# Last batch: node scores from rows not yet normalised, normalisation behind the routing

## The diff under test

For the last batch only, TensorE transposes the rows of X, not those of XS, as soon as both halves of X are written, and forms raw scores x . w. VectorE has, in between, root and mean: it copies the transposed half after step 4 of the norm (`X2T_STEP = 5`), does steps 5 to 16, then writes into SC the part that does not need the scores, -mean * r * sum(w) + b (`score_shift`), and with one operation per tile SC = raw * r + SC. The four row normalisations come behind the routing. The sums of the node weights, on all partitions, come from two matmuls with a matrix of ones, done once with the node scores of batch 2 and copied to `node_sum`. The matrix of ones is a memset of GpSimd at the start. On TensorE, `rank(0)` now stands behind the node scores; `hold(18)` and `hold(2)` are replaced by `hold(4)` and `hold(3)`.

```diff
+            link(nc.gpsimd.memset(ones32[:, :], 1.0))
             const(nc.gpsimd.memset(onesb[:, :], 1.0))
...
             def second_norm_pe(b):
-                pe.wait_ge(xn_ready, XN2_TURN(b))
+                if b == B - 1:
+                    pe.wait_ge(a_free, turn["o", b, 0] + 1)
+                    pe.wait_ge(d_free, turn["o", b, 1] + 1)
+                else:
+                    pe.wait_ge(xn_ready, XN2_TURN(b))
+                rows_of = X if b == B - 1 else XS
                 for k in range(KT):
-                    transposes(("x2t", b, k), [XS[:, TB * b + t, P * k:P * (k + 1)] for t in range(TB)])
+                    transposes(("x2t", b, k), [rows_of[:, TB * b + t, P * k:P * (k + 1)] for t in range(TB)])
...
+                if b == B - 2:
+                    for k in range(KT):
+                        last = nc.tensor.matmul(ps[:, w * TB:w * (TB + 1)], ones32[:, :], NODET[:, k, :],
                                                 start=(k == 0), stop=(k == KT - 1))
...
             project_o(B - 1)
+            hold(4)
+            second_norm_pe(B - 1)
+            hold(3)
+            node_scores_pe(B - 1)
...
             rank(0)
-            hold(18)
-            second_norm_pe(B - 1)
-            hold(2)
-            node_scores_pe(B - 1)
             pe.wait_ge(sel_ready, 2)
...
             def evac_scores(b):
                 w = SETS * NODES
                 dve.wait_ge(d_full, turn["n", b, 0] + 1)
+                if b == B - 2:
+                    nc.vector.tensor_copy(node_sum[:, :], ps_d[:, w * TB:w * (TB + 1)])
                 for t in range(TB):
-                    last = nc.vector.tensor_tensor(SC[:, TB * b + t, :], ps_d[:, w * t:w * (t + 1)], nbb[:, :], ALU.add)
+                    n = TB * b + t
+                    if b == B - 1:
+                        last = nc.vector.scalar_tensor_tensor(
+                            out=SC[:, n, :], in0=ps_d[:, w * t:w * (t + 1)], scalar=y0[:, n:n + 1], in1=SC[:, n, :],
+                            op0=ALU.mult, op1=ALU.add)
+                    else:
+                        last = nc.vector.tensor_tensor(SC[:, n, :], ps_d[:, w * t:w * (t + 1)], nbb[:, :], ALU.add)
                 last.then_inc(d_free, 1)
+
+            def score_shift(b):
+
+                lo, hi = TB * b, TB * (b + 1)
+                link(nc.vector.scalar_tensor_tensor(out=shift[:, :], in0=mv[:, lo:hi, 0], scalar=-1.0, in1=y0[:, lo:hi],
+                                                    op0=ALU.mult, op1=ALU.mult))
+                for t in range(TB):
+                    last = nc.vector.scalar_tensor_tensor(out=SC[:, lo + t, :], in0=node_sum[:, :], scalar=shift[:, t:t + 1],
+                                                          in1=nbb[:, :], op0=ALU.mult, op1=ALU.add)
+                link(last)
...
-            for step in range(1, LN_STEPS + TB):
+            for step in range(1, X2T_STEP):
                 second_norm(B - 1, step)
             evac(("x2t", B - 1, 1), copy(XT[:, 1, :], ps_d[:, :]))
+            for step in range(X2T_STEP, LN_STEPS):
+                second_norm(B - 1, step)
+            score_shift(B - 1)
             evac_scores(B - 1)
             for step in range(ROUTE_STEPS + TB):
                 route(T - TB, T, step)
+            for step in range(LN_STEPS, LN_STEPS + TB):
+                second_norm(B - 1, step)
```

More of the change, by code:

```diff
@@ L65 @@
 X2T_LATE, NODE_LATE = 0, 2
+X2T_STEP = 5
 LN_PER_UNIT = 2
@@ L114, in build @@
         onesb = sb("onesb", [P, P], BF16)
+        ones32 = sb("ones32", [P, P])
+        node_sum = sb("node_sum", [P, SETS * NODES])
+        shift = sb("shift", [P, TB])
         iota_row = sb("iota_row", [P, P])
@@ L888, in node_scores_pe @@
                         last = nc.tensor.matmul(ps[:, w * t:w * (t + 1)], XT[:, k, P * t:P * (t + 1)], NODET[:, k, :],
+                                                start=(k == 0), stop=(k == KT - 1))
+                if b == B - 2:
+                    for k in range(KT):
+                        last = nc.tensor.matmul(ps[:, w * TB:w * (TB + 1)], ones32[:, :], NODET[:, k, :],
                                                 start=(k == 0), stop=(k == KT - 1))
```

## What the kernel has to compute

```python
x = x + tanh(g_xattn) * xattn(ctx, layernorm(x), ...)
xn = layernorm(x)                       # (x - mean) / sqrt(var + eps), no gain or bias
for _ in range(4):                      # for each of the trees q, k, v
    score = einsum('nd,nd->n', xn, node_w[cur]) + node_b[cur]
    cur = 2 * cur + 1 + (score >= 0)
leaf = cur - 15
out = relu(xn @ w1[leaf] + b1[leaf]) @ w2[leaf] + b2[leaf]
x = x + tanh(g_ffn) * softmax(q @ k.T / 16) @ v
```

## Where the time went without the edit

| | us |
|---|---|
| median of 3 timed runs | 562.97 (562.13 to 563.65) |
| profiled execution | 561.54 |
| its span | 559.4 |
| TensorE busy (matmuls) | 453.9 |
| VectorE busy | 345.1 |
| ScalarE busy | 202.9 |
| GpSimd busy | 139.6 |

### Profiler output for the unedited kernel

One profiled execution on the slowest core, in us unless ns is written; L12 is line 12 of the kernel. 1 busy time (PEld: TensorE's weight loads), 2 busy tenths in 40 slices (PEclk: granted clock), 3 DMA queues, 4 the chain that ended last, 5 costly groups with the idle time before them and its releaser, 6 DMA issues.

```text
span 559.4 us, 9566 instructions
## 1 busy us (share of the span) xinstructions
PE 453.9 (81%) x2907; PEld 277.9 (50%) x2907; DVE 345.1 (62%) x1093; ACT 202.9 (36%) x420; POOL 139.6 (25%) x165
## 2 busy tenths in 40 slices
PE   3658859979889698889988872049898898989998
PEld 2243334434554245535454451038686685657766
DVE  4836487788667885597748567305656656644442
ACT  3200214446344253355635600004444353343332
POOL 8400330050002500000000002756255444575000
PEclk9877797999999798999989996569999999999999
DMA  8662195032900219000700198556785875644001
GB/s 251 167 192 62 39 226 114 3 115 83 183 1 29 86 41 188 1 3 2 222 5 4 34 179 167 192 181 198 236 264 181 232 230 180 202 129 121 32 28 57
DMA packets 60744, 68.00 MB, mean 122 GB/s; under 512 B 6039, under 2 KB 56020, under 8 KB 60692
## 3 DMA queue, kind: packets, MB, share of 16 engines
q1 hardware_dynamic: 54615, 54.24, 35.9%
q0 software_dynamic: 5152, 12.95, 7.6%
q10 hardware_dynamic: 928, 0.20, 0.2%
HBM read 40.20 MB, written 26.87 MB: 120 GB/s over the span
## 4 chain that ended last, share of the span: by engine, by line
PE 59%; DVE 22%; issue 6%; DMA 5%; POOL 3%; DVEq 1%; ACT 1%; ACTq 1%; SPq 0%; POOLq 0%
PE ps_exp L822 5%; PE ps_pv L839 5%; PE ps_max L800 5%; PE ps_max L1031 4%; PE ps_exp L1013 4%; DVE ps_max L1201 4%; PE ps_a L1044 3%; PE ps_max L1060 3%; PE ps_d L1044 3%; POOL xs_dram L538 3%; PE ps_d L760 3%; PE ps_a L1082 3%; PE ps_d L1082 2%; DMA QK<-MT 2%; PE ps_d L735 2%
## 5 line engine op out<-in xcount | busy, mean ns | idle before, releaser
L650 ACT ACTIVATE PT<-ps_exp 128x512 f32<-128x512 f32 (+1 forms) x176 | 94.3, 558 | 134.3 <-PE ps_exp L827 133.3
L1201 DVE CUSTOM_DVE_ANT_0 ps_max<-ps_max,maskw 128x384 f32<-128x384 f32 (+1 forms) x128 | 79.6, 635 | 41.0 <-PE ps_max L800 39.1
L538 POOL DMA_INDIRECT xs_dram<-XS,POSI x48 | 46.7, 974 | 190.2 <-DVE POSI L1431 155.6
L800 PE MATMUL ps_max<-QK 96*128 96x128 bf16 (+3 forms) x256 | 67.3, 316 | 19.3 <-DVE MX L1201 13.7
L822 PE MATMUL ps_exp<-QK 99*128 99x512 bf16 (+3 forms) x256 | 66.1, 312 | 3.6 <-DMA QK<-MT 3.6
L706 ACT ACTIVATE PT<-ps_max,B1T 64x128 f32<-64x128 f32 x93 | 33.7, 363 | 48.3 <-PE ps_max L1031 41.1
L1013 PE MATMUL ps_exp<-ident,Q 128*128 128x128 f32 x192 | 27.4, 288 | 28.5 <-DMA Q<-xs_dram 28.5
L839 PE MATMUL ps_pv<-PT,VA 128*32 128x128 f32 (+3 forms) x512 | 49.2, 460 | 0.0
L1204 DVE TENSOR_REDUCE MX<-ps_max 128x2 f32<-128x512 f32 (+1 forms) x48 | 32.5, 688 | 21.2 <-PE ps_max L804 21.1
L822 PEld LDWEIGHTS ps_exp<-QK 99*128 99x128 bf16 x256 | 24.1, 101 | 41.8 <-ACT PT L650 15.9
L800 PEld LDWEIGHTS ps_max<-QK 96*128 96x128 bf16 x256 | 22.2, 101 | 44.4 <-DVE MX L1201 22.1
(11 more groups left out here) (194 smaller groups left out, 804.2 us busy)
## 6 DMA issues: line engine op xcount, KB each, us to landing
ys_dram<-PARTS SPq DMA_DIRECT2D x45, 256.0 KB, 3.0
QK<-parts_dram SPq DMA_DIRECT2D x36, 256.0 KB, 7.1
parts_dram<-PARTS SPq DMA_DIRECT2D x16, 384.0 KB, 2.6
Q<-xs_dram SPq DMA_DIRECT2D x24, 256.0 KB, 3.5
QK<-parts_dram SPq DMA_DIRECT2D x24, 128.0 KB, 2.7
X<-in_x_dram SPq DMA_DIRECT2D x4, 512.0 KB, 9.3
out_dram<-X SPq DMA_DIRECT2D x16, 128.0 KB, 1.7
XS<-in_ctx_dram SPq DMA_DIRECT2D x3, 512.0 KB, 6.5
```

Source lines behind the costliest of these rows:

```text
L538: nc.gpsimd.indirect_dma_start(out=xs_dram[s][:, :], out_offset=bass.IndirectOffsetOnAxis(ap=POSI[:, c:c + 1], axis=0), in_=XS[:, t, :], i ...
L650: nc.scalar.activation(PT[:, grp % 2, heads[0]:heads[-1] + 1, START[j]:START[j] + w], ps_exp[:, k % EXP_BANKS, 0:w * len(heads)].rearrange ...
L800: last = nc.tensor.matmul(ps[:, a, :], q_of(b, HG * hg + h, ROWS, P * i, P * (i + 1)), k_of(b, HG * hg + h, ROWS, 0, w), start=(a == 0), s ...
L1201: nc.vector.tensor_tensor_reduce(scores, scores, maskw[:, S - w:S], 1.0, LOWEST, ALU.add, ALU.max, MX[:, b % 2, hg, i, heads[0]:heads[0] + ...
```

## Forecast, written ahead of the run

A chain of waits alternating between VectorE and TensorE, from last attention to leaf phase, was taken as the bound. Gains 3.82 - 0.44 - 0.25 = 3.1 us, from 562.97, gave 559.8 us, range 557.8 to 562.2.

## Measured

The edit saved 0.69% of the run time.

| | before | after |
|---|---|---|
| median, us (22 runs each) | 562.31 (559.31 to 566.42) | 558.97 (556.30 to 561.94) |
| ratio after / before | | 0.9931, 95% interval 0.9914 to 0.9949 |
| profiled execution | 561.54 | 558.47 |
| its span | 559.4 | 556.7 |

A forecast was written before the change was run, and what follows sets the result against it.

The forecast's parts named there:

- Transposes: Last batch, TensorE: start 0.04 us after the last X addition; four fillers ahead cost nothing or 0.05 us.
- The copy: VectorE's copy of the transposed half: waits for nothing, starts at 330.18, takes 0.70 us; node scores follow from 331.01.
- VectorE was the bound: Last batch's seam: scores ready 1.1 us before VectorE finishes its shift, so VectorE sets the pace, not TensorE.
- The new operations on 45 columns: VectorE, shift and final scores: four scale-and-add operations take 0.60 us, between 0.47 and 0.98; two such groups.
- Gain at the threshold: Start of the last batch's routing: 334.68 instead of 338.50, a gain of 3.82 us (3.1 to 4.1).
- Rows behind the routing: Four VectorE normalisations, 1.39 us, delay the copy of the totals; 0.95 covered by its wait for TensorE, 0.44 us lost.
- Batch 2: Two more 45-column matmuls on TensorE in the last attention stretch cost 0.25 us; VectorE's extra copy is covered.
- GpSimd's memset: Kernel start: one more 128x128 memset, 0.20 us, free because the split's engine idled 2.90 us; at most 0.5.
- Sum: Whole kernel: 3.82 - 0.44 - 0.25 = 3.1 us gained, between 2.3 and 3.7.
- The clock: TensorE before the last node scores: upper clock holds without the eighteen fillers, since a 2.33 us pause had not lowered it.
- The first rival: Last node scores at the lower clock take 3.9 instead of 1.97 us; gain 2.3, time 560.7; chance 0.05.
- The other rivals: Gain lost at scatters meeting the leaf-weight load, 562.7 us, chance 0.10; leaf phase longer at lower clock, slower, chance 0.05.

The follow-up runs named there:

- ScalarE's copy: Changed kernel with both halves of the transposed rows copied by ScalarE: ratio to the kernel before 0.9928, median 559.41 us.
- rows first: Changed kernel with the four row normalisations ahead of shift and routing again: routing begins 7.96 us after the last X addition (6.66 in the changed kernel).
- the kernel with the sums alone: Kernel before plus only the matrix of ones, two batch 2 matmuls and the node_sum copy: 18.21 us from batch 2's scores to the last X addition, against 17.76.
- the later copy: Changed kernel with VectorE's copy of the transposed rows six steps later (X2T_STEP 11): routing begins 7.29 us after the last X addition, scores 2.50 us.
- the kernel with the longest pause: Changed kernel with the copy of the transposed rows after all sixteen steps (X2T_STEP 17): routing begins 7.94 us after the last X addition, scores 1.95 us.
- the one with 20 fillers: Changed kernel with 20 filler matmuls behind the first half's rank: scatter positions 13.83 us after the last X addition, 0.38 later than in the changed kernel.
- constant scale: Changed kernel with constant 1.0 as scale of the four shift operations: they took 0.55 us against 0.79; routing began 0.24 us earlier.
- the one with 27 fillers: Kernel before with 27 filler matmuls in place of 18 ahead of the transposes: ratio to the kernel before 0.9989 (0.9963 to 1.0015).
- the last four timed kernels: Changed kernel again, ratio 0.9913; with ScalarE copying, 0.9928; with ScalarE also normalising rows, 0.9899; kernel before with 27 fillers, 0.9989.

## Looking back

### Why the prediction was right, point by point

*Transposes* began 0.11 us after the last X addition (0.04 foreseen). The four fillers ended at 328.63, with it, and did not delay them: without fillers they began 0.09 after it.

*The copy* began at once behind step 4, at 1.86 us after the addition, as worked out (330.18 - 328.34 = 1.84); the scores at 2.69 against 2.67. VectorE was the bound, as said; removing its work (ScalarE's copy) or adding to it (rows first) moved the threshold by nearly what was removed or added (0.60 of 0.70 and 1.30 of 1.39), and delaying TensorE's scores by 2.4 us cost only 1.28.

*The new operations on 45 columns* were the mis-sized term: 0.79 us for four, not 0.60, and this twice. It lay within the bounds (0.47 to 0.98), but I took the value by the wrong row: the two rows read no scale from memory, and that is what costs 0.06 us each here. 0.4 us lost; 0.1 of it came back where the root's steps started under the end of the copy. Gain at the threshold 3.54, not 3.82.

*Rows behind the routing* cost 0.26, not 0.44. The first of the four starts 0.08 before the last routing operation has ended, the copy of the totals 0.07 before the fourth has. The copy did not wait for TensorE, as said.

*Batch 2* cost 0.45, not 0.25: a record in the trace was taken for a matmul (the sixteen of L888 are eight in the code). GpSimd's memset is hidden: the first split still finds its engine idle, for 3.27 us in the changed kernel's trace (2.90 in the earlier trace rows).

*Sum*: 3.33 - 0.45 = 2.88 by the traces, 3.13 foreseen, both within 2.3 to 3.7. That they lie this close is in part luck: the new operations and batch 2 were priced 0.4 and 0.2 us too low, the rows behind the routing 0.2 too high, and 0.1 came back at the root.

*The clock*. The step "a pause of 2.33 us did not lower it" was one execution read as a rule. In the kernel with the sums alone, the same pause between the same instructions was followed by the fall ahead of the scores (3.61 us), for 1.66 us at the positions; whether that kernel's two added matmuls had a part in it is not shown. The sentence that the Trainium skill (TensorE: Matmul & The Clock Gate, Part 1) has on this, that activity releases the throttle, agrees with the kernels without fillers (scores of 2.65 us) and with the later copy (2.50 us). It does not tell which execution loses the clock: the kernel with the longest pause, 3.25 us, kept it, and the one with 20 fillers lost it while TensorE was busy. The first rival, the lower clock at the scores, is thus a real mechanism, and its chance of 0.05 rested on that one execution. Near the changed order it struck twice: without fillers it cost nothing, since the slack took it up, and with the later copy, which had spent the slack, 0.55. In the five traces whose order on TensorE up to the scores is the changed kernel's (itself twice, rows first, fillers behind, constant scale) the scores took 1.95 us. In the order before there is no slack behind the scores, and all of a fall counts.

*The other rivals*. The scatters kept their pace: in all kernels 25.7 to 26.0 us from the positions to the first leaf matmul. In the changed kernel the leaf weights' last load lands at 352.2, when seven scatters have begun (four in the kernel before):

```profile
341.90 10.34 SPq L429 DMA_DIRECT2D PT<-in_L_ffn_v_b_dram  x1
...
344.73 1.00 POOL L543 DMA_INDIRECT xs_dram<-XS,POSI  x1 [0.30 <-issue]
...
347.30 0.96 POOL L543 DMA_INDIRECT xs_dram<-XS,POSI  x1 [0.30 <-issue]
```

The leaf phase started as before, its first group 2.04 us and its second 1.10 (2.05 and 1.10 in the earlier trace rows).

*What stays open*: the timed ratios, 0.9931 and 0.9913, say 3.9 and 4.9 us, more than the 3.7 at the top of the forecast gain; the time itself, 558.97, lies in the forecast's 558.6 to 561.4. The traces of the seam say 2.9, a ratio of 0.9949, at the edge of the first interval and outside the second. A part of the rest lies outside the span, where the prediction had no term. Time less span is 2.14 to 2.32 us in every run of the kernel before for which the span is on record, and of the one with 27 fillers, and 1.75 to 1.96 in every run of the changed kernel and of those made from it. The kernel before with the sums alone has 1.82, so this comes with the part for batch 2 and the start; why, no run shows. With these 0.37 us the traces say 3.25, a ratio of 0.9942: inside the first interval and just outside the second, which ends at 0.9941. What is left, 0.6 and 1.7 us, is not explained. A fall of the clock at the scores of the order before could add up to 1.66 us, but no trace of the kernel before shows one. Chance in the long part ahead of the seam can do as much: batch 2's scores begin between 308.4 and 313.4 us in the fourteen traces, in no order that follows the edits.

### What to carry to other kernels

Where an exposed chain alternates between two engines, ask which of its steps are linear: here the scale and shift of a norm could follow the matmul, which put TensorE's transposes and scores beside VectorE's root and left one engine as the bound. Then the rest of that engine's work is what to move: to an idle engine (here 0.7 to 0.8 us by the traces, too little for the timed runs to show), or behind the point where it must wait anyway (1.05 us here). Price a new small operation by a row of the same operand kinds (a scale read from memory is one), and count against the code how many records an instruction leaves before dividing by them.

### What the runs showed of the hardware that was not expected

The granted clock can fall while TensorE is busy. In the kernel with 20 fillers it fell at about 332.5, when TensorE had been busy without a break since 329.99, stayed at 0.50 until about 336, and rose again under the same fillers. So fillers placed behind a pause can run at the lower clock, take longer than counted and delay the very matmul they are to help, by 0.98 us here.

The same pause can meet either level. With a pause of 2.33 us ahead of the same transposes and scores, the scores took 1.95 and 1.95 us in two traces of the kernel before, and 3.61 us in the kernel with two more matmuls 19 us before the pause. One profile shows one of these.

The time of whole executions goes with their mean granted clock: of the 40 timed executions of the kernel before that stand beside the last four timed kernels, the 11 with a mean granted clock above 0.9285 took 561.4 us on average, the 6 at or below 0.9205 took 566.1. This is 4.7 us, more than the 1.66 of a fall at the last scores, so most of it arises elsewhere; which is cause and which is effect, the runs do not show.
